# A two-layer graph convolution: TensorE's step in another order, the node rows turned three steps ahead

### What does this kernel compute?

```python
def _edgeconv(x, src, dst, wa, ba, g, be, rm, rv, wb, bb):
    x_i = x[dst]
    x_j = x[src]
    m = jnp.concatenate([x_i, x_j - x_i], axis=-1)
    m = jax.nn.relu(m @ wa.T + ba)
    m = (m - rm) * (g * jax.lax.rsqrt(rv + BN_EPS)) + be
    m = m @ wb.T + bb
    return jax.ops.segment_sum(m, dst, num_segments=x.shape[0])

h = _edgeconv(x, src, dst, w1a, ...)
h = jax.nn.relu(h)
h = h / jnp.maximum(jnp.linalg.norm(h, axis=-1, keepdims=True), NORM_EPS)
y = _edgeconv(h, src, dst, w2a, ...)
out = _layernorm(x + y, axis=-1)
```

### What was edited?

The same instructions are issued, in another order. TensorE's step i now runs: first products of the edges and of the nodes of step i+1; turning of the edge rows of step i+2; message products of step i+1; node sums of both halves of step i, then one-hot sums of both halves; last the turning of the node rows of step i+3. ScalarE rounds the node rows and copies the edge rows one step earlier, and VectorE makes the rest of the node rows one step earlier. In layer 1 VectorE adds both halves of the residual of step i-1 together, and ScalarE normalises the six tiles of step i-2 within one step. Waits are added where an order no longer implies them (`xl_made`, `act_made`, `mrest_made`). Loads of node rows are issued five steps ahead in the sequence of the queue, behind `xt_ps`; residual rows come by halves, and stores with a lag of one or two steps. Layer starts and ends are adapted.

```diff
                 def step(i, slot):
-                    turn_edges(i + 1, 1 - slot)
...
-                    if exists(i, 1):
-                        turn_nodes(i + 1, 1 - slot)
-                        node_sums(i, slot, 0)
-                    edge_sums(i, slot, 0)
                     edge_first_products(i + 1, 1 - slot)
                     node_first_products(i + 1, 1 - slot)
...
-                    message_products(i + 1, 1 - slot)
-                    if exists(i, 1):
-                        node_sums(i, slot, 1)
-                    edge_sums(i, slot, 1)
+                    if exists(i, 1) and to_come(i + 2):
+                        turn_edges(i + 2, slot)
+                    message_products(i + 1, 1 - slot)
+                    if n == 0 and isinstance(i, int):
+                        set_work(i)
+                    if exists(i, 1):
+                        node_sums(i, slot, 0)
+                        node_sums(i, slot, 1)
+                    edge_sums(i, slot, 0)
+                    edge_sums(i, slot, 1)
+                    if not exists(i, 1):
+                        turn_edges(2, 0)
+                    if n == 0 and isinstance(i, int):
+                        set_done(i)
+                    if to_come(i + 3):
+                        turn_nodes(i + 3, 1 - slot)
...
                 def turn_nodes(i, slot):
                     pe.wait_ge(L["x_loaded"][slot], slot_loads(i, slot))
                     for s in range(HALVES):
+                        if exists(i, 1):
+                            pe.wait_ge(L["xl_made"], i * HALVES - 1 + s)
...
                 def edge_first_products(i, slot):
                     pe.wait_ge(L["gt_made"], i + 1)
+                    if exists(i, 1):
+                        pe.wait_ge(L["mrest_made"], i)
...
                 def node_first_products(i, slot):
+                    if exists(i, 1):
+                        pe.wait_ge(L["act_made"], i)
...
 # ScalarE
                 def step(i, slot):
-                    copy_edges(i + 1, 1 - slot)
-                    if exists(i, 1):
-                        round_nodes(i + 1, 1 - slot)
-                    if n == 0:
-                        if exists(i, 1):
-                            root_of(i - 1, 1 - slot)
-                        relu_out(i, slot, 0)
-                    elif exists(i, 2):
-                        normalise(i - 2, slot, 1)
+                    if exists(i, 1) and to_come(i + 2):
+                        round_nodes(i + 2, slot)
                     relu_messages(i + 1, 1 - slot)
-                    if n == 1 and exists(i, 2):
-                        normalise(i - 2, slot, 2)
+                    if n == 0 and exists(i, 1):
+                        root_of(i - 1, 1 - slot)
+                    elif n == 1 and exists(i, 2):
+                        normalise(i - 2, slot, (0,))
+                    relu_nodes(i + 1, 1 - slot)
+                    round_messages(i + 1, 1 - slot)
                     if n == 1 and exists(i, 1):
                         root_of(i - 1, 1 - slot)
-                    round_messages(i + 1, 1 - slot)
-                    relu_nodes(i + 1, 1 - slot)
+                    if to_come(i + 2):
+                        copy_edges(i + 2, slot)
                     if n == 0:
+                        relu_out(i, slot, 0)
                         relu_out(i, slot, 1)
-                    elif exists(i, 1):
-                        normalise(i - 1, 1 - slot, 0)
+                    elif exists(i, 2):
+                        normalise(i - 2, slot, (1, 2, 3, 4, 5))
...
 # VectorE
                 def step(i, slot):
                     if exists(i, 1):
+                        for s in range(HALVES):
+                            if n == 0:
+                                square_sums(i - 1, 1 - slot, s)
+                            else:
+                                residual(i - 1, 1 - slot, s)
                         if n == 0:
-                            square_sums(i - 1, 1 - slot, 1)
                             floor(i - 1, 1 - slot)
+                        if to_come(i + 2):
+                            turn(i + 2, slot)
+                        if n == 0:
+                            inverse_root(i - 1, 1 - slot)
+                            normalise(i - 1, 1 - slot)
                         else:
-                            residual(i - 1, 1 - slot, 1)
...
+                            variances(i - 1, 1 - slot)
                     if n == 0:
...
                         between(i)
-                        square_sums(i, slot, 0)
-                        messages(i + 1, 1 - slot)
-                    else:
...
+                    place(i + 1, 1 - slot)
+                    messages(i + 1, 1 - slot)
+                    if n == 1 and exists(i, 1):
+                        inverse_root(i - 1, 1 - slot)
+                        shift_of(i - 1, 1 - slot)
...
 # the ends of layer 1
-                    residual(LAST, 0, 0)
                     variances(LAST - 1, 1)
                     inverse_root(LAST - 1, 1)
                     shift_of(LAST - 1, 1)
+                    residual(LAST, 0, 0)
                     residual(LAST, 0, 1)
...
 # loads
                 def step(i, slot):
-                    if exists(i, 2):
-                        load(L, i, slot)
                     if L.n == 1 and exists(i, 1):
-                        load_residual(i - 1, 1 - slot)
-                    if exists(i, 4):
-                        store(i - 4, slot)
+                        for s in range(HALVES):
+                            load_residual(i + 1, 1 - slot, s)
+                    if exists(i, lag):
+                        store(i - lag, (slot + lag) % 2)
+                    if to_come(i + 5):
+                        load(L, i + 5, 1 - slot)
```

More of the change, by code:

```diff
@@ L253, in layer @@
             L.sems["x_loaded"] = [sem(f"x_loaded_{n}_{s}") for s in range(2)]
-            L.sems["res_loaded"] = [sem(f"res_loaded_{n}_{s}") for s in range(2)]
+            L.sems["res_loaded"] = [sem(f"res_loaded_{n}_{s}_{h}") for s in range(2 * n) for h in range(HALVES)]
             L.sems["rows_gathered"] = [sem(f"rows_gathered_{n}_{s}") for s in range(2)]
@@ L299, in over_steps, with to_come, all_steps @@
                     step(i + j, j % 2)
+        def to_come(i):
+            return not isinstance(i, int) or i <= LAST
+        def all_steps(eng, step, first=0, unrolled=2):
+            over_steps(eng, step, first, LAST - 4, unrolled)
+            for i in range(LAST - 4, LAST):
+                step(i, i % 2)
         def over_nodes(eng):
@@ L343, in _, with load_residual @@
                     sp.wait_ge(layers[0]["stored"][1], loads(LAST - 1))
-                def load_residual(i, slot):
+                lag = 1 + L.n
+                def load_residual(i, slot, s):
                     if exists(i, 2):
-                        sp.wait_ge(L["z1_added"], i - 1)
-                    sp.dma_start(res_in[:, slot, :, :], rows_of(x, i)).then_inc(L["res_loaded"][slot], 16)
+                        sp.wait_ge(L["z_read"][s], i - 1)
+                    sp.dma_start(res_in[:, slot, s, :], rows_of(x, i)[:, s, :]).then_inc(L["res_loaded"][2 * slot + s], 16)
                 def store(i, slot):
@@ L359, in step @@
                 def step(i, slot):
-                    if exists(i, 2):
-                        load(L, i, slot)
                     if L.n == 1 and exists(i, 1):
-                        load_residual(i - 1, 1 - slot)
-                    if exists(i, 4):
-                        store(i - 4, slot)
[L367 to L370, removed]
+                        for s in range(HALVES):
[4 more added lines that the diff above has]
+                        load(L, i + 5, 1 - slot)
+                if L.n == 1:
+                    for i in range(2):
+                        for s in range(HALVES):
+                            load_residual(i, i, s)
+                for i in range(2, 5):
+                    load(L, i, i % 2)
+                for i in range(4):
+                    step(i, i % 2)
                 if L.n == 0:
                     load_all()
-                with sp.Fori(4, LAST - 1, 2) as i:
+                with sp.Fori(4, LAST - 6, 2) as i:
                     step(i, 0)
                     step(i + 1, 1)
[L376 to L379, removed]
+                for i in range(LAST - 6, LAST):
+                    step(i, i % 2)
                 if L.n == 0:
@@ L385, in _ @@
                     load(layers[1], 1, 1)
-                for i in (LAST - 2, LAST - 1, LAST):
+                for i in range(LAST - lag, STEPS):
                     store(i, i % 2)
@@ L630, in step @@
-                    edge_sums(i, slot, 0)
                     edge_first_products(i + 1, 1 - slot)
                     node_first_products(i + 1, 1 - slot)
-                    if n == 0 and isinstance(i, int) and i % SET_STEPS == SET_STEPS - 4:
```

(89 more changed lines are left out.)

### What does the profiler show before the change?

The page is one execution under the profiler, slowest core; times in us unless marked ns, Lnnn a source line. Parts: engine busy times, 40 slices in busy tenths (PEclk is TensorE's granted clock), DMA queues, the critical chain, the costliest instruction groups (busy, mean ns, idle before and its releaser), DMA issues.

```text
span 1658.5 us, 47074 instructions
## 1 busy us (share of the span) xinstructions
PE 1592.4 (96%) x14502; PEld 1509.4 (91%) x14502; DVE 1491.9 (90%) x6577; ACT 1229.0 (74%) x2888; POOL 1023.1 (62%) x1074
## 2 busy tenths in 40 slices
PE   2899999999999999999979999999999999999995
PEld 2799999999999999999969999999999999999995
DVE  7699989999899998999849999999999999999996
ACT  1566666666666666666638888888888888888886
POOL 3676666666666666666546666666666666666661
PEclk9899999999999999999979999999999999999998
DMA  2565555555555555555537777777777777777774
GB/s 54 178 200 171 177 170 174 179 177 176 169 176 176 176 168 177 177 177 177 162 123 231 244 238 241 242 241 240 242 243 240 241 240 241 241 243 239 242 240 137
DMA packets 215909, 330.93 MB, mean 200 GB/s; under 512 B 30031, under 2 KB 198225, under 8 KB 215848
## 3 DMA queue, kind: packets, MB, share of 16 engines
q1 hardware_dynamic: 181671, 259.50, 47.5%
q0 software_dynamic: 34176, 70.80, 16.5%
HBM read 227.17 MB, written 103.02 MB: 199 GB/s over the span
## 4 chain that ended last, share of the span: by engine, by line
PE 92%; POOL 2%; DVE 2%; DMA 2%; issue 1%; ACT 1%; SPq 0%; DVEq 0%; POOLq 0%
PE ps_z L603 20%; PE ps_u L577 16%; PE ps_z L613 15%; PE ps_x L558 10%; PE ps_e L566 8%; PE ps_e L588 7%; PE ps_g L550 7%; PE ps_e L567 7%; PE ps_e L585 2%; POOL gathered L462 2%; DMA gathered<-in_x_dram,edge_idx 1%; DVE packed L913 0%; DVE found L908 0%; ACT y_out L769 0%; DMA win_src_i<-in_src_dram,win_idx 0%
## 5 line engine op out<-in xcount | busy, mean ns | idle before, releaser
L462 POOL DMA_INDIRECT gathered<-in_x_dram,edge_idx x524 | 512.9, 979 | 288.9 <-PE ps_g L550 134.4
L462 POOL DMA_INDIRECT gathered<-h_dram,edge_idx x524 | 496.6, 948 | 305.5 <-PE ps_g L550 149.3
L603 PE MATMUL ps_z<-wp,act_t 128*128 128x128 f32 x3144 | 438.1, 276 | 0.8 <-DVE wp L1039 0.6
L603 PEld LDWEIGHTS ps_z<-wp,act_t 128*128 128x128 f32 x3144 | 393.8, 192 | 1.8 <-ACT act_t L747 1.0
L577 PE MATMUL ps_u<-x_part,wl_part 128*128 128x384 f32 x1572 | 368.9, 370 | 2.6 <-ACT x_part L729 1.8
L613 PE MATMUL ps_z<-msg_part,onehot 128*128 128x128 bf16 x4716 | 349.7, 219 | 2.2 <-DVE msg_part L1085 2.1
L769 ACT ACTIVATE y_out<-y_sum,shift,rinv 128x128 f32<-128x128 f32 x786 | 343.8, 493 | 0.9 <-DVE shift L1144 0.9
L613 PEld LDWEIGHTS ps_z<-msg_part,onehot 128*128 128x128 bf16 x4716 | 308.4, 98 | 9.7 <-DVE onehot L1073 3.1
L577 PEld LDWEIGHTS ps_u<-x_part,wl_part 128*128 128x128 f32 x1572 | 283.3, 190 | 17.3 <-ACT x_part L729 2.1
L1065 DVE TENSOR_TENSOR x_part<-ps_x,x_part 128x384 fp32r<-128x384 f32 x524 | 264.6, 547 | 3.1 <-ACT x_part L729 3.1
L747 ACT ACTIVATE act_t<-ps_u,cols 128x768 f32<-128x768 f32 x262 | 235.1, 897 | 15.7 <-PE ps_u L577 15.7
(11 more groups left out here) (127 smaller groups left out, 2076.6 us busy)
## 6 DMA issues: line engine op xcount, KB each, us to landing
x_in<-in_x_dram SPq DMA_DIRECT2D x131, 384.0 KB
h_dram<-y_out SPq DMA_DIRECT2D x131, 384.0 KB, 2.5
x_in<-h_dram SPq DMA_DIRECT2D x131, 384.0 KB, 4.7
res_in<-in_x_dram SPq DMA_DIRECT2D x131, 384.0 KB
out_dram<-y_out SPq DMA_DIRECT2D x131, 384.0 KB, 3.1
gathered<-in_x_dram,edge_idx POOLq DMA_INDIRECT x524
gathered<-h_dram,edge_idx POOLq DMA_INDIRECT x524
all_src_i<-in_src_dram SPq DMA_DIRECT2D x1, 488.3 KB
```

What stands on the lines that cost most here:

```text
L462: nc.gpsimd.indirect_dma_start(out=gathered[:, slot, k, :], out_offset=None, in_=IN[L.n], in_offset=bass.IndirectOffsetOnAxis(ap=edge_idx[ ...
L603: nc.tensor.matmul(ps_z[0:PN, s, t * C:(t + 1) * C], act_t[:, slot, at:at + PN], wp[:, n, :], start=(t == 0), stop=False)
```

### What were the times without the change?

| what | value |
|---|---|
| time, median of 3 runs | 1661.52 us (1659.96 to 1662.34) |
| the profiled execution: time / span | 1660.4 us / 1658.5 us |
| TensorE matmul busy | 1592.4 us, 96% of the span |
| TensorE weight load busy | 1509.4 us, 91% |
| VectorE busy | 1491.9 us, 90% |
| ScalarE busy | 1229.0 us, 74% |
| GpSimd busy | 1023.1 us, 62% |
| chain that ended last | PE 92%, POOL 2%, DVE 2%, DMA 2%, issue 1%, ACT 1% |

### What did the forecast say?

TensorE was taken to bound both layers. A gain of 11.8 us over 262 steps less 1.6 us at the layer ends made 10 us, taken as 8: 1653.5 us, 8 times in 10 between 1643 and 1667.

### Did it help?

The kernel needs nearly the same time, 0.21% more.

The changed kernel took 1664.01 us (median of 11 runs, 1661.84 to 1666.48) against 1660.97 us before in the same session (11 runs, 1658.53 to 1662.34): ratio 1.0021, interval 1.0012 to 1.0030. That is 3 us more where 8 us less was forecast. The profiled execution took 1666.48 us, with a span of 1664.7 us.

A forecast was written before the change was run, and what follows sets the result against it.

The forecast's parts named there:

- TensorE bounds the kernel: Both layers: TensorE busy 784.64 of 790 us from 850 to 1640 us, so only a denser TensorE sequence pays.
- a switch between fp32 and bf16: TensorE's step: changing product kind around one bf16 group was estimated at 0.02 and 0.03 us; one pair less saves 0.045 us.
- the other engines have room: Steady state: VectorE keeps some 0.44 us a step and ScalarE some 0.8 us, so no new wait was expected.
- the ends of the layers: End of each layer: VectorE does one more half of sums behind the last products, about 0.8 us a layer, 1.6 in all.
- The gain of a step: TensorE's step: running all eighteen bf16 one-hot products together saves 0.045 us a step, 11.8 us over 262 steps.
- the other groups keep neighbours of the same kinds, nearly: TensorE's step outside the one-hot products: neighbouring kinds stay nearly the same; no gain or loss was counted.
- VectorE's room: VectorE's steps: 58.12 us not busy over 131 steps, read as some 0.44 us a step, so no new wait.
- The strongest case against the forecast: Both layers: VectorE's spare time is used up, TensorE waits 0.1 us each step, about 1678 us; slower overall got 0.19.

### Why was the prediction wrong?

The forecast was 1653.5 us, 8 us less than before, on these grounds: TensorE bounds the kernel, eighteen one-hot products in one run save a switch between fp32 and bf16 worth 0.045 us a step, the other engines have room, and the ends of the layers cost 1.6 us. The kernel took 1664.0 us, 3 us more than before.

**The main cause.** The order of TensorE did make its step shorter, from 5.98 to 5.92 us. Two side effects of the orders that were changed to match took more than it gave: above all a loop turn on VectorE in layer 1 that nothing covers any more, and four loads that slid into the running steps. With the loads put back at the start and VectorE's loop of layer 1 written out, the changed kernel took 1646.8 us, 0.8% less than the kernel before (ratio 0.9920, 0.9904 to 0.9937). With the loop written out alone it took 1651.0 us (ratio 0.9942), with the loads put back alone 1659.3 us (ratio 0.9998).

**TensorE bounds the kernel: right before the change, wrong after it.** Before, the chain of waits was 92% TensorE. After, it was 42% TensorE and 45% VectorE. In layer 1 VectorE became the limit.

**The gain of a step: right in direction, wrong in its reason.** The prediction compared start-to-start times with a count of columns at 2.4 GHz, and laid the 0.02 and 0.03 us that were left on the switches around a group of bf16 products. But nine one-hot products took 0.50 us before and eighteen take 1.01 us after; six node sums took 0.67 us and twelve take 1.34 us. Running the halves together gave nothing, and that the forecast of 0.045 us a step lies near the gain is luck. The sentence that failed is that the other groups keep neighbours of the same kinds, nearly. What changed is the instruction ahead of the first products of the edges, fp32 with 256 columns. Behind the bf16 one-hot products the first of them starts 271 ns ahead of the second; behind the fp32 turning of node rows, 218 ns. That is 0.053 us of the 0.067 that a step gained; the bias product and the turning of the edge rows give some 0.01 us each, and the turning of the node rows takes 0.008 us back. What the prediction took for a switch, 56 ns against 53 and 112 against 107, is in every product of a group, in its middle as at its edges. When the turning was put ahead of the one-hot sums, with the halves still together, the step went back to 5.97 us and the time up by 13.8 us. The price behind bf16 depends on who follows: for the turning of the node rows, fp32 with 128 columns, it is 117 ns for the first product where 109 ns is usual. By the Trainium skill, TensorE: Matmul & The Clock Gate, "Weight-path perf modes — Fast Weight Load (FWL) and DoubleRow", the fast weight load serves full 128-column weights that are not fp32, so an fp32 load behind a short bf16 product is the one that could stick out. The traces agree that fp32 loads are longer (192 ns mean for the node sums, 98 ns for the one-hot sums). They also show the load in the place of the loss: the second product starts 24 ns behind the end of its own load in either order, and that load begins 56 ns after the first product behind bf16 and 2 ns after it behind fp32. That a shorter load would win the 53 ns back was not tried.

**VectorE's room: the step that turned the sign in layer 1.** The prediction took the time in which VectorE was not busy, 58.12 us over 131 steps, as 0.44 us of room in each, and so expected no new wait. More than half of it is no room. 14.70 us of it lie before 900 us, at the start of the layer; from 900 to 1600 us, some 117 steps, VectorE was not busy for 40.52 us, 0.35 us a step. Of this 24.0 us, 0.2 us a step, are waits for another engine; the rest are pauses between instructions, and such pauses stay when nothing is waited for (25.48 us in the same stretch with both side effects repaired, 1.5 us of them put down to a wait). The shorter step of TensorE took 0.067 us of the 0.2. VectorE's own busy time grew by about as much, from 5.64 to 5.70 us a step (659.48 and 674.52 of the 700 us), with the messages, the inverse root and both residual halves now end to end; that this order is what made it grow was not shown. What was left, measured at the turn, is about 0.04 us a step: of a turn of 0.49 us, 0.32 us reached TensorE and 0.17 us were made up in four steps. A loop of two steps cost 8.7 us more than the loop of four; the same loop written out in the old order changed nothing (1660.4 us against 1659.7). The strongest case against the forecast had named this engine, but as a wait of 0.1 us in every step of both layers; it was 0.11 us on the mean (6.03 against 5.92 us), in layer 1 alone, and 0.10 us of it went when the loop was written out. In layer 0 VectorE's steps are written out in both kernels, so there is no turn there.

By the Trainium skill, Advanced Engine Details and Errata, "Control Flow Timing", a compare-and-branch takes about 108 ns. The idle time at a turn, 0.49 us, is over four times that, so the branch by itself does not explain it; what else is in it stays open.

**The loads: left out of the sum.** The prediction said nothing of the queue, though the change moves its loads. The call that loads 1.46 MB of edge lists kept its place in the text, behind four steps of the queue, but those steps had got loads that wait for TensorE's later steps. It moved from 41 us to 76.5 us. There it held up a store and a load of node rows, TensorE idled 5.79 us, and its granted clock was 0.50 for 6.8 us; a step took 15.02 us. With the loads put back, it took 6.59 us, and the clock stayed at 2.4 GHz. The first three steps grew by 2.8 us in that run, so the whole repair was worth 5.9 us by the first 12 steps of the two profiled executions, and 3.8 us by the ratios.

**The ends of the layers: near at the last one, wrong at the change of layer.** Forecast was a loss of 0.8 us a layer. From the last step's messages to the end the span grew from 22.74 to 23.95 us. The change of layer did not grow: the three steps over it took 36.33 us before and 35.04 us after.

### What carries over to other kernels?

Read an engine's room from what it waits for others in the stretch, not from its share of idle time. When the limiting engine gets faster by 1%, look at what occurs once in a loop on the next one: here 0.49 us once in four steps was free before and cost 0.8% after, and writing the loop out won it back. When loads are given a new order, go through every issue that shares the queue, the unchanged ones too, and ask what each now stands behind.

### What did the runs show of the hardware?

- The same fp32 product of 256 columns starts 271 ns ahead of its next behind bf16 products and 218 ns behind fp32 ones. One change of neighbour was worth 0.8% of the kernel. In both cases the next product started 24 ns behind the end of its own weight load of 0.19 us.
- A turn of VectorE's loop idles the engine for 0.49 us with four steps in it and 0.37 us with two.
- At one idle stretch of 5.79 us TensorE's granted clock fell to 0.50 and stayed there for 6.8 us. The first products of the nodes took 2.28 us there and 1.24 us at full clock.
